# Contraction over 192 features as 128 + 64 rows with shared rests, and attention-times-values in chunks spread over steps

**Profiler page.** The page is one execution under the profiler, slowest core; times in us unless marked ns, Lnnn a source line. Parts: engine busy times, 40 slices in busy tenths (PEclk is TensorE's granted clock), DMA queues, the critical chain, the costliest instruction groups (busy, mean ns, idle before and its releaser), DMA issues.

```text
span 133.1 us, 3418 instructions
## 1 busy us (share of the span) xinstructions
PE 123.9 (93%) x1183; PEld 79.8 (60%) x1183; DVE 66.8 (50%) x263; ACT 63.8 (48%) x204; POOL 39.5 (30%) x99
## 2 busy tenths in 40 slices
PE   6999999999998897999799889999969999999992
PEld 2354765466665653666455545776455679886881
DVE  2699319656459476486718634666530233510041
ACT  2112322784559867366916963954277210314400
POOL 6313073000029426063806841837050000300000
DMA  3999991000786968841000000000000000010011
GB/s 103 243 279 232 360 272 39 0 5 0 205 231 185 202 170 228 226 119 49 0 0 7 0 0 5 2 0 0 5 0 0 5 0 0 0 34 30 0 32 44
DMA packets 8192, 11.03 MB, mean 83 GB/s; under 512 B 1408, under 2 KB 6752, under 8 KB 8176
## 3 DMA queue, kind: packets, MB, share of 16 engines
q1 hardware_dynamic: 7552, 10.11, 28.0%
q10 hardware_dynamic: 336, 0.34, 1.2%
q0 software_dynamic: 288, 0.36, 1.1%
HBM read 5.06 MB, written 0.44 MB: 41 GB/s over the span
## 4 chain that ended last, share of the span: by engine, by line
PE 82%; DVE 5%; ACT 5%; POOL 3%; issue 3%; ACTq 0%
PE psum L857 10%; PE psum L969 9%; PE psum L996 9%; PE psum L871 9%; PE psum L794 7%; PE psum L1006 6%; PE psum L980 6%; PE psum L936 5%; PE psum L920 5%; PE psum L907 3%; DVE att L705 3%; ACT att L520 3%; PE psum L962 2%; POOL att L500 2%; PE psum L849 2%
## 5 line engine op out<-in xcount | busy, mean ns | idle before, releaser
L520 ACT ACTIVATE att<-att,nmax 128x288 f32<-128x288 f32 x36 | 18.9, 525 | 8.9 <-DVE nmax L705 8.9
L705 DVE CUSTOM_DVE_ANT_0 att<-psum,att 128x288 f32<-128x288 f32 x36 | 15.7, 446 | 5.2 <-PE psum L929 3.3
L497 POOL TENSOR_SCALAR textw<-att,rsum 128x32 f32<-128x32 f32 x32 | 9.3, 290 | 27.6 <-DVE rsum L643 27.6
L500 POOL TENSOR_SCALAR att<-att,rsum 128x256 f32<-128x256 f32 (+1 forms) x36 | 17.2, 480 | 1.0 <-DVE rsum L643 1.0
L936 PE MATMUL psum<-idf,att 128*128 128x128 f32 x72 | 13.5, 285 | 2.2 <-ACT attT L354 1.0
L936 PEld LDWEIGHTS psum<-idf,att 128*128 128x128 f32 x72 | 8.0, 141 | 9.5 <-issue 4.8
L996 PE MATMUL psum<-xnT,w_s 96*128 96x256 f32 (+1 forms) x48 | 12.5, 409 | 0.2 <-ACT xnT L529 0.2
L871 PE MATMUL psum<-wv_s,xnT 96*128 96x384 f32 (+2 forms) x32 | 12.6, 524 | 0.0
L969 PE MATMUL psum<-attT,v 128*32 128x288 f32 x192 | 12.5, 408 | 0.0
L475 POOL TENSOR_TENSOR rstd<-vareps,neghalf 128x1 f32<-128x1 f32 (+2 forms) x6 | 4.4, 726 | 26.3 <-DVE vareps L614 26.3
L794 PE MATMUL psum<-warm 128*128 128x512 bf16 x29 | 9.8, 478 | 1.2 <-DVE act_dummy L587 1.2
(11 more groups left out here) (112 smaller groups left out, 198.8 us busy)
## 6 DMA issues: line engine op xcount, KB each, us to landing
att<-tpos SPq DMA_DIRECT2D x32, 144.0 KB, 2.7
w_s<-in_w SPq DMA_DIRECT2D x2, 576.0 KB, 12.8
wv_s<-in_wv SPq DMA_DIRECT2D x1, 576.0 KB, 7.7
wo_s<-in_wout SPq DMA_DIRECT2D x1, 576.0 KB, 10.8
attT<-in_bucket_mask SPq DMA_DIRECT2D x1, 447.5 KB, 10.7
wqT_s<-in_wqT SPq DMA_DIRECT2D x1, 386.0 KB, 8.5
wq_s<-in_wq SPq DMA_DIRECT2D x1, 384.0 KB, 9.5
wk_s<-in_wk SPq DMA_DIRECT2D x1, 384.0 KB, 10.0
```

What stands on the lines that cost most here:

```text
L500: nc.gpsimd.tensor_scalar(e, e, rsum[:, g:g + 1], 1.0, ALU.mult, ALU.mult).then_inc(weights_done, 1)
L520: nc.scalar.activation(e, e, ACT.Exp, bias=nmax[:, g:g + 1], scale=-1.0, accum_out=esum[:, g:g + 1]).then_inc(exp_done, 1)
L705: last = nc.vector.tensor_tensor_reduce(e, bank[:, 0:N], e, -1.0, BIG, ALU.add, ALU.min, nmax[:, g:g + 1])
```

**Starting point.**

| what | before |
|---|---|
| median of 3 runs | 135.2 us (134.97 to 135.24) |
| the profiled execution's own time | 134.94 us |
| its span in the profile | 133.1 us |
| granted clock of TensorE | 1.00 |
| TensorE, matmuls: busy, instructions | 123.9 us (93%), 1183 |
| TensorE, weight loads: busy | 79.8 us (60%) |
| VectorE busy | 66.8 us (50%) |
| ScalarE busy | 63.8 us (48%) |
| GpSimd busy | 39.5 us (30%) |
| share of TensorE in the chain that ended last | 82% |

**Reference program.**

```python
h = concatenate([tok(x), txt], axis=1)                  # (2, 288, 192)
z = layernorm(h)
q, k, v = (z @ Wq) / 8, z @ Wk, z @ Wv                  # 8 heads of 64, 64, 96
logits = (q + content_bias) @ k.T + relative_shift((q + pos_bias) @ (pos @ Wpos).T)
h = h + (softmax(logits) @ v) @ Wout + bout
z = layernorm(h)
out = h + gelu(z @ W1.T + b1) @ W2.T                    # 192 -> 768 -> 192, float32
```

**Patch.** Features are split as 128 + 64. The normalised rows are written with their last 64 features twice, so that after the transposition these lie on rows 0 to 63 and on rows 64 to 127. Matmuls over the last 64 ("rests") take the lower or the upper rows by turns, and up to four items in a row issue all their rests first. For this the list is reordered: queries and keys alternate in groups of four, some values stand side by side, and feed-forward items stand in pairs. The bucket weights of the position logits ("wa") are formed in two items with a transposition, and their bias is added by VectorE instead of by an extra row of the contraction. The three chunks of "o" come in three successive steps, the first two steps after the last tile of their heads; their banks are all taken at the first chunk. Four "f1" items and the "x2T" of two tiles come earlier. Loads of weights are split to match.

```diff
-O_FIRST = 4
+O_FIRST, O_STEP = 2, 1
@@ plan_items
+    add("waT", eng="A")
+    add("v", 2, 0, eng="A")
     add("wa", eng="A")
-    add("v", 2, 0, eng="A")
...
-    add("q", 0, 0, eng="A")
+    for p in (0, 1):
+        add("q", 0, p, eng="A")
+        add("k", 0, p, eng="V")
     for n in (3, 4):
         add("v", n, VH - 1, eng="V")
-        add("aT", n - 3, eng="A")
-    add("q", 0, 1, eng="A")
+    add("aT", 0, eng="A")
+    add("aT", 1, eng="A")
     add("aT", 2, eng="V")
-    fill = [("k", 0, 0), ("k", 0, 1)]
-    fill += [(kind, 0, p) for p in range(2, PAIRS) for kind in "qk"]
+    fill = {BURST: [(kind, 0, p) for p in (2, 3) for kind in "qk"]}
...
-    filler = {0: [("aT", 3), ("aT", 4), ("q", 1, 0), ("k", 1, 0)], 1: bands(0, 4),
-              2: bands(4, 8) + [("q", 1, 1)], 3: [("k", 1, 1)] + bands(8, 10), 4: bands(10, 14), 5: bands(14, 18),
-              6: [("v", 3, 0)], 7: [("v", 4, 0)], 8: [("q", 1, 2)], 10: [("k", 1, 2)], 12: [("q", 1, 3)],
-              14: [("k", 1, 3)]}
+    filler = {0: bands(0, 4), 1: both(0, 2), 2: bands(4, 8), 3: bands(8, 10), 4: bands(10, 14), 5: bands(14, 18),
+              6: [("v", 3, 0), ("v", 4, 0)], 10: both(2, 4)}
...
-    early = {per + LAG + 8: ("y", 1), per + LAG + 9: ("y", 2), G + LAG - 3: ("x2T", 1), G + LAG - 2: ("x2T", 2)}
+    f1 = [("f1", 0, m) for m in range(HID)]
+    early = {per + LAG + 8: [("y", 1)], per + LAG + 9: [("y", 2)], G - 2: [("x2T", 1)], G - 1: [("x2T", 2)]}
+    for g in (G, G + 2):
+        early[g] = [f1.pop(0), f1.pop(0)]
...
             if ready and ready[0][0] <= g:
-                nth = ready.pop(0)[1]
-                for c in range(3):
-                    add("o", nth, c)
+                add("o", *ready.pop(0)[1:])
             if t == 2:
-                ready.append((g + O_FIRST, b * H // 4 + h))
+                ready += [(g + O_FIRST + O_STEP * c, b * H // 4 + h, c) for c in range(3)]
@@ VectorE: normalise
-                    nc.vector.tensor_scalar(xn[:, n, :], h[:, n, :], meanvar[:, n, 0:1], rstd[:, n:n + 1],
+                    nc.vector.tensor_scalar(xn[:, n, 0:D], h[:, n, :], meanvar[:, n, 0:1], rstd[:, n:n + 1],
+                                            ALU.subtract, ALU.mult)
+                    nc.vector.tensor_scalar(xn[:, n, D:], h[:, n, TP:D], meanvar[:, n, 0:1], rstd[:, n:n + 1],
                                             ALU.subtract, ALU.mult).then_inc(xn_ready, 1)
@@ ScalarE: emptying of wa and waT, three instructions each
+                elif kind == "waT":
+                    nc.scalar.activation(waT_s[:, 0:D], bank[:, 0:D], ACT.Copy, scale=DK ** -0.5)
+                    nc.scalar.activation(waT_s[:, D:2 * TP], bank[:, TP:D], ACT.Copy, scale=DK ** -0.5)
+                    last = nc.scalar.copy(waT_s[:, 2 * TP:], bank[:, D:D + 1])
@@ TensorE
+            def rest_of(i):        # for q and k; v and f1 alike
...
+                    nc.tensor.matmul(bank[:, 0:N], wqk_s[rows, p * 128:(p + 1) * 128], xnT[rows, 1, b * N:b * N + N],
+                                     start=True, stop=False)
+            def add_rest(i):
+                for n in range(i, rest_runs.get(i, i)):
+                    if n > i and n >= 8:
+                        pe.wait_ge(emptied[items[n - 8][2]], emptied_upto[n - 8])
+                    rest_of(n)
...
                 elif kind in ("q", "k"):
-                    for k in range(KT):
-                        last = nc.tensor.matmul(bank[:, 0:N], w_s[:, k, p * 128:(p + 1) * 128],
-                                                xnT[:, k, b * N:b * N + N], start=(k == 0), stop=(k == KT - 1))
+                    add_rest(i)
+                    last = nc.tensor.matmul(bank[:, 0:N], w_s[:, p * 128:(p + 1) * 128], xnT[:, 0, b * N:b * N + N],
+                                            start=False, stop=True)
...
                     if c == 0:
-                        for ahead in (1, 2):
-                            pe.wait_ge(emptied[items[i + ahead - 8][2]], emptied_upto[i + ahead - 8])
+                        banks = [index["o", nth, cc] for cc in range(3)]
+                        for later in banks[1:]:
+                            pe.wait_ge(emptied[items[later - 8][2]], emptied_upto[later - 8])
```

More of the change, by code:

```diff
@@ L84, in plan_items @@
         add("xnT", n, eng="A")
-    add("q", 0, 0, eng="A")
+    for p in (0, 1):
+        add("q", 0, p, eng="A")
+        add("k", 0, p, eng="V")
     for n in (3, 4):
         add("v", n, VH - 1, eng="V")
-        add("aT", n - 3, eng="A")
-    add("q", 0, 1, eng="A")
+    add("aT", 0, eng="A")
+    add("aT", 1, eng="A")
     add("aT", 2, eng="V")
-    fill = [("k", 0, 0), ("k", 0, 1)]
-    fill += [(kind, 0, p) for p in range(2, PAIRS) for kind in "qk"]
+    fill = {BURST: [(kind, 0, p) for p in (2, 3) for kind in "qk"]}
     order = band_order(CHUNKS)
     for n, c in enumerate(order):
[L95 to L98, removed]
+        for it in fill.get(n, []):
+            add(*it)
+        if n == 2 * BURST:
+            add("aT", 3)
+            add("aT", 4)
         add("T", 0, c)
@@ L128, in plan_items @@
             if ready and ready[0][0] <= g:
-                nth = ready.pop(0)[1]
-                for c in range(3):
-                    add("o", nth, c)
+                add("o", *ready.pop(0)[1:])
             if t == 2:
-                ready.append((g + O_FIRST, b * H // 4 + h))
[L134 to L140, removed]
+                ready += [(g + O_FIRST + O_STEP * c, b * H // 4 + h, c) for c in range(3)]
+        for it in early.get(g, []):
+            add(*it, eng=engines[it[0]])
+    tail = [("o", nth, c) for _, nth, c in ready]
     tail += [("y", 0), ("y", 3), ("y", 4)] + f1
@@ L146, in plan_items, with rests_shared, lower_half, early_fusion_kernel @@
     return items
-def early_fusion_kernel(nc, xpat, txt, wpat, tok_b, wq, wqT, wk, wv, wout, bout, wpos, cols, w1, w2,
-                        ident, bucket_mask, out):
+def rests_shared(items):
+    runs, first = {}, 0
+    while first < len(items):
+        kind = items[first][0]
+        last = first + 1
+        if kind in ("q", "k", "v", "f1"):
+            while (last < len(items) and last - first < 4
+                   and (items[last][0] == kind if kind in ("v", "f1") else items[last][0] in ("q", "k"))
+                   and lower_half(items[last]) != lower_half(items[last - 1])):
+                last += 1
+            runs[first] = last
+        first = last
+    return runs
+def lower_half(item):
+    kind, key, _ = item
+    if kind == "v":
+        return (key[0] - 1) % 2
+    if kind == "f1":
+        return key[1] % 2
+    return int(kind == "k")
+def early_fusion_kernel(nc, xpat, txt, wpat, tok_b, wq, wqT, wk, wqk, wv, wv_tail, wout, bout, wpos, cols, w1,
+                        w1_tail, w2, ident, bucket_mask, out):
     KP, KT, BP = xpat.shape
@@ L157, in early_fusion_kernel @@
     NTILES = 1 + 2 * B
-    HDK = wq.shape[2]
+    HDK = wq.shape[1]
     PAIRS = HDK // 128
@@ L161, in early_fusion_kernel @@
     H = HDK // DK
-    HDV = wv.shape[2]
+    HDV = wv.shape[1]
     DV = HDV // H
-    HID = w1.shape[2] // 128
+    HID = w1.shape[1] // 128
+    REST = D - TP
     F = wpos.shape[0]
@@ L171, in early_fusion_kernel @@
     STRIP = 4
-    BIAS = KP
     NS = 32
@@ L186, in early_fusion_kernel @@
     G = B * PER
-    assert NP == 2 * TP and NT == 32 and U * H == 128 and STRIP * H == 32 and SPLIT * NB <= NS and H % 4 == 0 and B == 2
+    assert NP == 2 * TP and NT == 32 and 2 * REST == TP and U * H == 128 and STRIP * H == 32 and SPLIT * NB <= NS and H % 4 == 0 and B == 2
     items = plan_items(B, H, PAIRS, CHUNKS, HID, VH, LAG)
     index = {(kind, *key): i for i, (kind, key, _) in enumerate(items)}
+    rest_runs = rests_shared(items)
     with ExitStack() as ctx:
@@ L545, in _ @@
                 elif kind == "wa":
-                    src = bank[:, 0:KT * H * NB].rearrange("p (k f) -> p k f", k=KT)
-                    nc.scalar.activation(wv_s[0:KP, :, HDV:], src[0:KP], ACT.Copy, scale=DK ** -0.5)
-                    last = nc.scalar.copy(wv_s[BIAS:BIAS + 1, 0, HDV:], src[BIAS:BIAS + 1, 0, :])
+                    src = bank[:, 0:3 * TP].rearrange("p (k a f) -> p k a f", k=3, a=PAIRS)[:, :, :, 0:2 * NB]
+                    for k in range(2):
+                        nc.scalar.copy(wv_s[:, k, HDV:].rearrange("p (a f) -> p a f", a=PAIRS), src[:, k])
+                    last = nc.scalar.copy(biasb[:].rearrange("p (a f) -> p a f", a=PAIRS), src[:, 2])
+                elif kind == "waT":
+                    nc.scalar.activation(waT_s[:, 0:D], bank[:, 0:D], ACT.Copy, scale=DK ** -0.5)
+                    nc.scalar.activation(waT_s[:, D:2 * TP], bank[:, TP:D], ACT.Copy, scale=DK ** -0.5)
+                    last = nc.scalar.copy(waT_s[:, 2 * TP:], bank[:, D:D + 1])
                 elif kind == "k":
@@ L679, in _ @@
                     n, rows, c0 = (key[0], TP, VW) if kind == "v" else (0, B * NT, 0)
```

(99 more changed lines are left out.)

59 lines of the change are left out of this document (34 added, 25 removed).

**Outcome.** Run time went up by 6.2%.

| what | before | after |
|---|---|---|
| median | 135.19 us (134.97 to 135.24, 4 runs) | 144.13 us (142.5 to 146.83, 4 runs) |
| ratio to before, 95% interval | | 1.0625 (1.0526 to 1.0723) |
| profiled execution, its span | 134.94 us, 133.1 us | 143.65 us, 141.8 us |
| granted clock of TensorE, mean | 1.00 | 0.976 |
| TensorE matmuls busy, idle in the span | 123.9 us, 9.2 us | 124.0 us, 17.8 us |

The account below looks back on a forecast made before the run. The prediction took TensorE to bound the kernel wherever the change acts. Its terms summed as 135.2 - 6.5 (overlapped passes) + 3.0 (added costs) - 0.7 (filled waits) = 131.0 us, with a range of 128.6 to 133.6 us.

Parts of the forecast that it names:

- That two 64-row halves run side by side, 6.5 us in all: In 192-feature products, lower-row and upper-row passes of neighbouring items overlap, 8 in 5 slots or 4 in 3: saves 6.5 us.
- 1.8 in queries and keys (3.5 forecast): Projections of queries and keys: four runs of four items save 12 slots at 0.29 us, 3.5 us.
- 0.6 in values (1.2): Value products: three pairs of items save 3 slots at 0.39 us, 1.2 us.
- 0.8 in feed-forward (1.8): First feed-forward product: one run of four and four pairs save 7 slots at 0.26 us, 1.8 us.
- That a 64-row pass costs what a 96-row one costs: Second half of each 192-feature product: a 64-row pass should take as long as a 96-row one.
- the 0.26 us forecast for it: First feed-forward product: each slot saved by overlapping passes was put at 0.26 us.
- "TensorE waiting before the first wide value product, about +1 us": At the first wide value product, TensorE waits because bucket weights pass through ScalarE twice: about +1 us.
- "VectorE's longer splits and the banks ... about +1 us": VectorE's longer splits and the banks that a run or a spread chunk needs early cost about +1 us.
- That early banks cost little, and longer waits later 1 us,: Early banks share about +1 us with VectorE's splits; longer waits between 60 and 100 us lose about +1 us.
- The prediction's strongest way to the other side: Spread chunks take three banks early; TensorE waits at chunks and runs, 8 us, 136.5 us; chance of slower 0.07.
- the +1 us forecast for longer waits between 60 and 100 us: Between 60 and 100 us, where TensorE already waits 3.5 us, part of the saving is lost: about +1 us.
- "The spread chunks and the four feed-forward items moved forward fill waits ... about -0.7 us": Spread chunks and moved feed-forward items fill TensorE waits such as the 1.0 us one at 97.39 us: about -0.7 us.

Follow-up runs that it names:

- part 1 alone: The changed kernel with attention-times-values chunks, second transpositions and feed-forward items placed as before; start and fillers stay as changed: 139.04 us, ratio 1.027.
- Without sharing: Against part 1 with its waits taken out, every item issues its own 64-row product just ahead of its 128-row product: 147.80 us, ratio to before 1.094.
- part 1 with its waits taken out: Against part 1 alone, third and fourth tiles normalised before bucket-weight splits, bucket-weight transpositions before the last two wide value products: 137.42 us, ratio to before 1.006.
- part 2 alone: The kernel before with only the spread chunks and the earlier second transpositions and feed-forward items: 140.48 us, ratio 1.030.

**Why the prediction was wrong.**

It forecast 131.0 us, 3% faster; the kernel took 144.13 us, 6.6% slower by the medians. TensorE was busy for 124.0 us against 123.9, and stood still for 17.8 us against 9.2: what was to be saved in its work did not come, and new waits did. There are two causes of nearly the same weight, one in each part of the change. First, TensorE, which had been busy without a gap from 10 us to the first scores, now waits there: part 1 alone, the 128 + 64 rows with their order but the old chunks, took 139.0 us instead of 135.5 (1.027 times), with the first scores 5.2 us later, at 43.48 instead of 38.31 us. Second, part 2, the spread chunks of attention times values with the earlier feed-forward items, which was to gain time, alone came to 1.030 times the time before. The two ratios (1.0266 and 1.0299) multiply to 1.057 of the 1.0625; the rest fits stretches at half clock, but no run isolates it.

- **That two 64-row halves run side by side, 6.5 us in all,** was right as a mechanism, and half of the size came. Without sharing the kernel lost 12.5 us of span. Where nothing holds a run up the forecast is met: the four items of queries and keys from 58.67 to 61.88 us in the trace of part 1 with its waits taken out take 3.21 us, and the same four took 4.00 us before (1.07, 0.98, 0.98 and 0.97 us), 0.79 less against a forecast of 0.87. Two wide value products take 2.89 us instead of 3.36 (1.63 and 1.73), the six items of the second feed-forward group 5.55 instead of 6.47 us; pairs of the first group save 0.01 to 0.23 us each. But over the whole kernel, with part 1 alone at full clock, TensorE's busy time fell from 123.9 to 120.7 us, by 3.2 us: 1.8 in queries and keys (3.5 forecast), 0.6 in values (1.2), 0.8 in feed-forward (1.8). Two of the four runs there took 3.58 and 4.04 us, held up by banks, and the prediction had no term for changes of shape.
- **That a 64-row pass costs what a 96-row one costs** was wrong where it stands beside 128-row passes. Alternating, with every item for itself, four passes take 1.36 us instead of the 0.98 us of four 96-row passes, 0.19 us for each change of shape. The Trainium skill, "TensorEngine Tiling (Array Packing)", section "Key Properties", says that changing the tiling mode, unlike changing the tile, drains TensorE; the trace agrees in that a change has a price, 0.19 us, though a weight load that does not start ahead may be part of it. It fits that a pair of feed-forward items saves less than the 0.26 us forecast for it, and that the old list with the new layout, where few rests find a partner, was no way out (149.4 us, at a mean clock of 0.942).
- **"TensorE waiting before the first wide value product, about +1 us"** was near: 0.70 us. **"VectorE's longer splits and the banks ... about +1 us"** is the step of part 1 that failed. VectorE's chain holds back the normalised rows of the next tiles (waits of 1.16 and 0.38 us), since sharing rests leaves 1.22 instead of 1.80 us of products behind the tile that VectorE works on; and the three transpositions of bucket weights, which had stood between other products, now come in one lump, whose emptying on ScalarE and VectorE is followed by a wait of 2.43 us. The prediction read the diff's new order as free: in place of about 1 us, these waits make 4.0 us, of the 4.7 ahead of the first bands. With only the normalising and those transpositions moved forward, part 1 went from 1.027 to 1.006 times the time before. That these waits were on its path is shown; that nothing is left after them is not, since the kernel still was no faster than before.
- **That early banks cost little, and longer waits later 1 us,** was half right. With the bands earlier, the eight rests of the second run took 2.9 us instead of 1.17, because each item needs a bank that ScalarE and VectorE have not emptied yet. The same page of the Trainium skill warns, under "Gotcha 1: PSUM Pressure", that row tiling raises the pressure on PSUM, as different row tiles write different banks; the 2.9 us agree. The prediction's strongest way to the other side, that chunks and runs wait for early banks, some 20 waits of 0.4 us and 8 us in all, is there in a small measure. In the changed kernel the first chunk waits 0.88 and 1.12 us at the first two groups for score tiles that VectorE has yet to empty; by the list of items these hold the bank of the third chunk. The third run of queries and keys waits 1.00 us for a score tile. That is 3.0 us in three waits. (The 136.5 us that it gave for this case are not the sum of its terms either: 135.2 - 6.5 + 8 is 136.7.) Of the +1 us forecast for longer waits between 60 and 100 us, a part is seen: in part 1 with its waits taken out, of the 0.79 us that the fourth run saves 0.20 us are left at the first chunk (10.72 us from the first text scores to it, 10.92 before).
- **"The spread chunks and the four feed-forward items moved forward fill waits ... about -0.7 us"** had the wrong sign: +3.0% (2.6 to 3.4%). The waits at transpositions were filled, 0.4 us of them are left of 2.2, but 4.9 us of others opened. The feed-forward items had been the cover of the last group's wait for its transposed weights. Taken from there they leave 1.95 us idle (1.99 us with both parts) and wait 0.79 us themselves, since the rows they need have only just been transposed. In the first two groups the first chunk, now two steps behind its last tile instead of four, waits 1.7 and 1.1 us in the trace of part 2 alone, where it had waited 0.6 and 0.5. The output projection waits 0.7 us behind the last chunk. These waits are read from the traces; no run takes them out one by one. The chunks of 32-column matmuls, set between 128-column transpositions, took 13.7 us in the changed kernel instead of 12.5 us for the same 192 passes; it fits that each chunk now has a change of shape on both sides, but no run isolates this.
- **The clock** was taken as 1.00 and was not. The changed kernel had 0.965 to 0.988 in its four runs. In its profiled execution a run of four queries and keys took 5.04 us (25.46 to 30.50) and another 5.73 us (47.65 to 53.38), where the part 1 kernel with its waits out took 3.30 and 4.04 us: 3.4 us in the two. Not all of it reaches the end: at the first text scores the changed kernel was 1.3 us behind part 1 alone, which ran at 1.00. Ahead of the first fall TensorE had waited 0.70, 1.16 and 0.38 us. The fall went away there when idle-filling matmuls stood in these waits, but came back at 50 to 60 and at 110 to 120 us and the time was no better (145.5 us). What brings it on in one kernel and not in the other stays open.

**What to carry to other kernels.**

Where TensorE is the full engine, a saving of its passes is worth only what the other engines can follow: before moving items in a static order, list for each moved item who must have finished before it, and what covered that wait so far. Count changes of matmul shape as a cost of their own, 0.19 us between 64 and 128 rows here; issue halves ahead of a product only where nobody waits for that product's early end; a split of 128 + 64 rows pays only if the 64-row halves come in runs, and a run needs as many free PSUM banks as it has items. Do not pull independent work forward from behind the last dependent item: it is that item's cover.

**What the runs showed of the hardware.**

A change between 64-row and 128-row matmuls costs 0.19 us with 288 columns in float32, with nothing else waiting, while 96-row and 128-row passes take the same time (0.98 and 0.97 us for four). In a run of four items the eight 64-row passes take 1.17 us. Without the one change that this holds it is 0.98 us (an estimate from the 0.19 us), 0.12 for a pass, half of a 128-row pass (0.24): two halves overlap in full. Half the clock (passes of 288 columns about 0.48 us apart) came at varying places and not in every run. Of two kernels with the same instructions up to 40 us, one had 0.83 from 20 to 30 us and the other 1.00, with TensorE busy in 8.47 and 8.40 us of the ten. Part 1 with its waits taken out had a mean clock under 0.99 in eight of ten runs, the kernel before in three of 13.
